# Group norm of a scan-attention layer: from TensorE to 32x32 transposes on VectorE

### What does this kernel compute?

```python
h = _layernorm(x, axis=-1) * (1 + ca) + sa
prev = jnp.concatenate([jnp.zeros_like(x[:, :1]), x[:, :-1]], axis=1)
xx = prev - x                                   # x is h here
lin = lambda mix, W: (x + xx * mix) @ W.T
r, alpha, g = sigmoid(lin(x_r, W_r)), sigmoid(lin(x_a, W_a)), sigmoid(lin(x_g, W_g))
decay, k, v = exp(-softplus(lin(x_w, W_w))), tanh(lin(x_k, W_k)), lin(x_v, W_v)
u = alpha * k * v
state = state * decay + u ; mixed = r * state    # a scan over the tokens
m = mixed.reshape(b * n, H, d // H)              # 16 groups of 32 channels
mn = (m - m.mean(-1)) / sqrt(m.var(-1) + 0.00064)
mn = mn * gn_w + gn_b
attn = mn * g @ W_out.T + b_out
x = x + ga * attn                                # then layer norm and the feed-forward part
```

### What does the change do?

The centring matrix, the group-mean matrix, the widening transposes and the Newton root leave the kernel. DVE now transposes each 128x512 chunk of the scan's result in 32x32 blocks, so that the 32 channels of a group lie along the free axis. It sums them, subtracts the mean with a broadcast operand, sums the squares (made by ACT), multiplies by the inverse root (made by POOL with `pow`) and transposes back; ACT applies the affine weights, DVE the gate. `turned` lies under the buffer of `wmod_y`, and `square` and `normed` under `y_hi`. The layer norm of the next block is applied by ACT instead of DVE, except ahead of the first block and of the feed-forward part. The first input of the feed-forward part is made between the pieces of the last block's phase g, from buffers of its own, and its transposes stand ahead of the last block's output projection.

```diff
             def body(i, before, after):
                 first = not before
-                project(i, 0, 0)
-                if before:
-                    variance(i - 1, 1)
-                    center_chunk(i - 1, 3)
-                project(i, 0, 1)
-                if before:
-                    variance(i - 1, 2)
-                project(i, 0, 2)
-                if before:
-                    variance(i - 1, 3)
-                project(i, 0, 3)
-                project(i, 1, 0)
-                project(i, 1, 1)
-                if before:
-                    widen(i - 1, 0)
-                    widen(i - 1, 1)
-                project(i, 1, 2)
-                if before:
-                    widen(i - 1, 2)
-                    widen(i - 1, 3)
-                project(i, 1, 3)
+                for m in range(2):
+                    for k in range(KC):
+                        project(i, m, k)
...
-                project(i, 5, 0)
-                project(i, 5, 1)
-                center_chunk(i, 0, after)
-                project(i, 5, 2)
-                center_chunk(i, 1, after)
-                project(i, 5, 3)
-                variance(i, 0)
-                center_chunk(i, 2)
+                for k in range(KC):
+                    project(i, 5, k)
...
             body(last, True, False)
-            center_chunk(last, 3)
-            for c in range(1, KC):
-                variance(last, c)
-            for c in range(KC):
-                widen(last, c)
-            output(last)
             for c in range(KC):
                 transpose_x(blocks, c)
+            output(last)
...
-            def center_out(i, c):
-                act.wait_ge(center_done, KC * i + c + 1)
-                act.activation(u[:, c, :], center_bank(c), ACT.Copy).then_inc(centered, 1)
-
-            def center_square(i, c):
-
+            def layer_norm(b):
+
+                act.wait_ge(ln_rstd, 2 * (b + 1))
+                for s in range(SUB):
+                    act.activation(xt[:, s, :], xt[:, s, :], ACT.Identity,
+                                   bias=negated[:, s:s + 1], scale=rstd[:, s:s + 1])\
+                       .then_inc(xn_ready, 1)
+
+            def group_square(i, c):
                 act.wait_ge(centered, KC * i + c + 1)
-                if c < 2:
-                    wait(act, wide_done, KC * i)
-                else:
-                    wait(act, o_stored[c % 2], 16 * 2 * i)
-                act.activation(squares[c], u[:, c, :], ACT.Square).then_inc(squared, 1)
-
-            def wide(j, c):
-
-                act.wait_ge(root_step, ROOT_STEPS * (j + 1))
-                act.activation(
-                    wides[c].rearrange("p (s g c) -> p s g c", s=SUB, c=GROUP),
...
+                act.wait_ge(turned_back, KC * j + c + 1)
+                act.activation(normed[:, c, :], normed[:, c, :], ACT.Identity,
+                               bias=gn_wb[:, 1, c:c + 1], scale=gn_wb[:, 0, c:c + 1])\
+                   .then_inc(affine_set, 1)
 
             def y_hi_chunk(j, c):
...
+                    dve.tensor_scalar(xt[:, s, :], xt[:, s, :], less_mean[:, s:s + 1],
+                                      rstd[:, s:s + 1], ALU.add, ALU.mult)\
                        .then_inc(xn_ready, 1)
 
...
-                dve.tensor_copy(y_hi[:, c, :], u[:, c, :]).then_inc(rs_hi_set, 1)
-                dve.wait_ge(rs_hi_set, KC * i + c + 1)
-                dve.tensor_tensor(y_lo[:, c, :], u[:, c, :], y_hi[:, c, :].bitcast(F32),
-                                  ALU.subtract).then_inc(rs_lo_set, 1)
-
-            def group_root(j):
-                dve.wait_ge(var_done, KC * (j + 1))
-                wait(dve, wide_set, KC * j)
-                dve.tensor_scalar(g_var[:], aux(0)[:, 0:SUB * HEADS], GN_EPS, None, ALU.add)\
-                   .then_inc(g_var_set, 1)
-                dve.wait_ge(g_var_set, j + 1)
-                inverse_root(dve, root_step, ROOT_STEPS * j, g_var[:], g_rstd[:],
-                             g_rstd[:].bitcast(I32), g_scratch[:])
-
-            def normalise(j, c):
-
-                dve.wait_ge(wide_done, KC * j + c + 1)
-                dve.scalar_tensor_tensor(u[:, c, :], aux(c + 1), gn_wb[:, 0, c:c + 1], u[:, c, :],
-                                         ALU.mult, ALU.mult).then_inc(normed, 1)
+                dve.transpose(turned[:, c, :], u[:, c, :]).then_inc(blocks_turned, 1)
+
+            def runs(tile, c):
+                return tile[:, c, :].rearrange("p (t e) -> p t e", e=GROUP)
+
+            def wide(tile, c):
+                return tile[:, c, :].unsqueeze(2).broadcast_to([P, RUNS, GROUP])
+
+            def group_sum(i, c):
+                dve.wait_ge(blocks_turned, KC * i + c + 1)
+                dve.tensor_reduce(g_sum[:, c, :], runs(turned, c), AXIS.X, ALU.add)\
+                   .then_inc(summed, 1)
+
+            def group_center(i, c):
+
+                dve.wait_ge(summed, KC * i + c + 1)
+                dve.scalar_tensor_tensor(runs(turned, c), wide(g_sum, c), -1.0 / GROUP,
+                                         runs(turned, c), ALU.mult, ALU.add).then_inc(centered, 1)
+
+            def group_variance(i, c):
+                dve.wait_ge(squared, KC * i + c + 1)
+                dve.tensor_reduce(g_sum[:, c, :], runs(square, c), AXIS.X, ALU.add)\
+                   .then_inc(var_summed, 1)
+
+            def group_scale(j, c):
+                dve.wait_ge(g_rstd_set, KC * j + c + 1)
+                dve.tensor_tensor(runs(turned, c), runs(turned, c), wide(g_rstd, c), ALU.mult)\
+                   .then_inc(scaled, 1)
+
+            def turn_back(j, c):
+                dve.wait_ge(scaled, KC * j + c + 1)
+                dve.transpose(normed[:, c, :], turned[:, c, :]).then_inc(turned_back, 1)
...
-                dve.wait_ge(normed, KC * j + c + 1)
+                dve.wait_ge(affine_set, KC * j + c + 1)
                 dve.wait_ge(act_out, 5 * KC * j + 4 * KC + c + 1)
-                dve.scalar_tensor_tensor(g_sig[:, c, :], u[:, c, :], gn_wb[:, 1, c:c + 1],
-                                         g_sig[:, c, :], ALU.add, ALU.mult).then_inc(gated, 1)
+                dve.tensor_tensor(g_sig[:, c, :], normed[:, c, :], g_sig[:, c, :], ALU.mult)\
+                   .then_inc(gated, 1)
 
...
             def body(i, before, after):
                 first, j = not before, i - 1
                 piece(i, 4)
+                if before:
+                    turn(j, 3)
+                    group_sum(j, 3)
                 piece(i, 5)
+                if before:
+                    group_center(j, 3)
+                    group_variance(j, 0)
                 piece(i, 6)
                 if before:
-                    group_root(j)
+                    group_variance(j, 1)
+                    group_variance(j, 2)
                 piece(i, 7)
+                if before:
+                    group_variance(j, 3)
+                    group_scale(j, 0)
+                else:
+                    split_lo(2)
+                for c in range(KC):
+                    piece(i, 8 + c)
+                    if before:
+                        turn_back(j, c)
+                        if c < KC - 1:
+                            group_scale(j, c + 1)
+                        else:
+                            gate_y(j, 0)
                 if first:
-                    split_lo(2)
-                piece(i, 8)
-                piece(i, 9)
-                if before:
-                    normalise(j, 0)
-                    gate_y(j, 0)
-                    normalise(j, 1)
-                    gate_y(j, 1)
-                piece(i, 10)
-                if before:
-                    normalise(j, 2)
-                    gate_y(j, 2)
-                    normalise(j, 3)
-                    gate_y(j, 3)
-                    y_lo_chunk(j, 0)
-                    y_lo_chunk(j, 1)
-                piece(i, 11)
-                if before:
-                    y_lo_chunk(j, 2)
-                    y_lo_chunk(j, 3)
-                else:
                     dve.wait_ge(gate_rows_done, 1)
                     dve.wait_ge(bias_in, 16)
                     gate_out(dve, gate, gate_raw, bias[:], mod_rows[0], gate_step, 0)
+                piece(i, 12)
+                if before:
+                    gate_y(j, 1)
+                    gate_y(j, 2)
+                piece(i, 13)
+                if before:
+                    gate_y(j, 3)
+                    y_lo_chunk(j, 0)
+                piece(i, 14)
+                if before:
+                    y_lo_chunk(j, 1)
+                    y_lo_chunk(j, 2)
+                piece(i, 15)
+                if before:
+                    y_lo_chunk(j, 3)
                 if after:
                     dve.wait_ge(x_in, 16 * (i + 2))
-                for n in range(12, 16):
-                    piece(i, n)
-                    if after:
-                        layer_norm_stats(i + 1, n - 12)
-                if after:
```

(263 more changed lines are left out.)

26 lines of the change are left out of this document (5 added, 21 removed).

### What did one profiled run look like?

One profiled execution on the slowest core, in us unless ns is written; L12 is line 12 of the kernel. 1 busy time (PEld: TensorE's weight loads), 2 busy tenths in 40 slices (PEclk: granted clock), 3 DMA queues, 4 the chain that ended last, 5 costly groups with the idle time before them and its releaser, 6 DMA issues.

```text
span 2888.3 us, 37555 instructions
## 1 busy us (share of the span) xinstructions
PE 2838.5 (98%) x12992; PEld 2334.4 (81%) x12992; DVE 1716.4 (59%) x2917; ACT 1108.9 (38%) x1827; POOL 447.1 (15%) x308
## 2 busy tenths in 40 slices
PE   7999999999999999999899999999999999999998
PEld 4688888888888888888778888888888888888887
DVE  6787877777777777777674343543434534345441
ACT  5565666665666666566331111111111111111111
POOL 2100000000000000000042222222222222222221
PEclk9999999999999999999899999999999999999999
DMA  6000000000000000000241001110011110111100
GB/s 221 15 30 26 18 15 29 29 29 29 15 15 29 29 29 29 15 18 26 106 147 44 17 27 44 44 44 30 13 44 44 44 44 0 44 44 44 44 15 15
DMA packets 55825, 111.06 MB, mean 38 GB/s; under 512 B 3432, under 2 KB 3816, under 8 KB 55280
## 3 DMA queue, kind: packets, MB, share of 16 engines
q1 hardware_dynamic: 55792, 110.63, 11.0%
HBM read 77.05 MB, written 33.57 MB: 38 GB/s over the span
## 4 chain that ended last, share of the span: by engine, by line
PE 49%; DVE 1%; issue 0%
PE f_ps L61 16%; PE f_ps L63 16%; PE f_ps L62 16%; PE f_ps L1281 1%; DVE h_lo L1417 0%; DVE xn L1434 0%; DVE x2t L1438 0%; DVE xn L1429 0%; DVE w_hi L1469 0%; DVE h_hi L1415 0%
## 5 line engine op out<-in xcount | busy, mean ns | idle before, releaser
L1351 ACT ACTIVATE hid<-f_ps,b 128x512 f32<-128x512 f32 x256 | 176.6, 690 | 1186.6 <-PE f_ps L63 1181.8
L61 PE MATMUL ps<-in_hi,w_hi 128*128 128x512 f32 x1536 | 611.4, 398 | 12.1 <-ACT u L660 4.6
L63 PE MATMUL ps<-in_hi,w_lo 128*128 128x512 f32 x1536 | 600.5, 391 | 0.0
L62 PE MATMUL ps<-in_lo,w_hi 128*128 128x512 f32 x1536 | 600.0, 391 | 0.0
L1424 DVE CAST hid_hi<-hid 128x512 fp32r<-128x512 f32 x256 | 110.0, 430 | 773.7 <-PE f_ps L63 759.3
L1485 POOL TENSOR_TENSOR hid_lo<-hid,hid_hi 128x512 fp32r<-128x512 f32 x256 | 381.8, 1491 | 992.4 <-DVE hid_hi L1424 992.4
L873 DVE TENSOR_TENSOR in_lo<-mixed_in,in_hi 128x512 fp32r<-128x512 f32 x384 | 278.8, 726 | 281.8 <-ACT in_hi L630 281.7
L61 PE MATMUL f_ps<-h_hi,w_hi 128*128 128x512 f32 x1024 | 400.6, 391 | 5.8 <-DVE h_lo L1417 5.8
L61 PE MATMUL f_ps<-w_hi,hid_hi 128*128 128x512 f32 x1024 | 404.3, 395 | 0.0
L63 PE MATMUL f_ps<-h_hi,w_lo 128*128 128x512 f32 x1024 | 399.9, 391 | 0.0
L62 PE MATMUL f_ps<-h_lo,w_hi 128*128 128x512 f32 x1024 | 399.8, 390 | 0.0
(11 more groups left out here) (120 smaller groups left out, 3175.2 us busy)
## 6 DMA issues: line engine op xcount, KB each, us to landing
xt<-in_x SPq DMA_DIRECT2D x17, 1024.0 KB, 5.3
o<-o_stage SPq DMA_DIRECT2D x64, 256.0 KB, 2.0
x2t<-in_x SPq DMA_DIRECT2D x16, 1024.0 KB, 5.3
xn<-o SPq DMA_DIRECT2D x16, 1024.0 KB, 6.2
out<-x2t SPq DMA_DIRECT2D x15, 1024.0 KB, 8.1
wmod_y<-in_wmod SPq DMA_DIRECT2D x4, 1024.0 KB, 10.0
w_raw<-in_W SPq DMA_DIRECT2D x1, 4096.0 KB, 13.7
w_raw<-in_W SPq DMA_DIRECT2D x4, 1024.0 KB, 16.2
```

What stands on the lines that cost most here:

```text
L61: pe.matmul(acc, a_hi, b_hi, start=first, stop=False)
L62: pe.matmul(acc, a_hi, b_lo, start=False, stop=False)
L63: return pe.matmul(acc, a_lo, b_hi, start=False, stop=last)
L1351: act.activation(hid[:, j % 2], up_bank[j % 2], ACT.Relu, bias=b1[:, j:j + 1])\
```

### How long did it take before?

| | before |
|---|---|
| median of three runs | 2891.19 us (2890.73 to 2891.88) |
| the profiled execution | 2890.44 us, its span 2888.3 us |
| TensorE (PE) busy | 2838.5 us, 98% of the span |
| VectorE (DVE) busy | 1716.4 us, 59% |
| ScalarE (ACT) busy | 1108.9 us, 38% |
| GpSimd (POOL) busy | 447.1 us, 15% |

### What was predicted before the run?

The prediction took TensorE to bound the attention blocks: 2891 us, less 112 us of work leaving TensorE, plus 10 us of new stalls, with about nothing for the attention's end, gave about 2790 us, range 2772 to 2835.

### What happened to the run time?

Change in run time: +2.0%.

The changed kernel takes 2949.22 us (2947.76 to 2949.5) against 2891.38 us beside it: a ratio of 1.0199, 95% interval 1.0181 to 1.0217. It is slower by 58 us, where 2790 us was forecast.

What follows compares the result with a forecast made beforehand.

Steps and rivals of the forecast that it cites:

- That TensorE bounds the blocks and loses 7.2 us of work in each: Attention blocks: TensorE, busy 199.4 of 200 us, sheds 7.2 us a block, 108 to 115 us over 15 to 16 blocks.
- That a pass of VectorE over a chunk costs about 0.69 us, the 32x32 transpose and the reduction too: Group norm on VectorE: six passes over each of 64 chunks, 0.69 or 0.75 us each, some 267 us added.
- That VectorE would be tight at 88% but below TensorE: Attention blocks: VectorE rises some 4.5 us to 69 to 70 us in a block of about 79.
- That new stalls would cost 5 to 15 us in all: Attention, mostly pieces 4 to 15: new stalls and short waits between dependent passes add 5 to 15 us.
- the forecast's own sum: Whole kernel: 2891 less 112 us of TensorE work plus 10 us of stalls, about 2790 us.
- the 10 us: Term in the whole kernel's sum for new stalls and short waits, given as 5 to 15 us.
- That the end of the attention would cost about nothing: After the last block's pieces: a DVE, ACT and POOL chain loses matmul steps, gains passes, about nothing net.
- The bad case named, VectorE passes at half the rate giving 2940 us: Blocks: passes at 1.3 us put VectorE at some 85 us, 89 with waits, about 2940 us; chance of slower 0.06.

### Why was the prediction wrong?

The kernel became 58 us slower because TensorE, relieved of 7 to 8 us of work a block, was given 10.6 us a block of waits and slow matmuls, and 20 us more at the end of the attention. The main cause is the layer norm's new place on ScalarE ahead of the output copies: moving two of those copies ahead of it, and nothing else, took the changed kernel from 2949.2 to 2851.7 us, which is faster than the kernel before (2891 us); putting the layer norm back on VectorE gave 2853.6 us.

- **That TensorE bounds the blocks and loses 7.2 us of work in each: right.** With the two ordering costs removed (two output copies ahead of the layer norm, and the power on POOL, the GpSimd engine, replaced by a multiplication, which leaves out the inverse root) a block takes 79.0 us where it took 86.0 us before the change, with some 0.9 us of one wait still in it.
- **That a pass of VectorE over a chunk costs about 0.69 us, the 32x32 transpose and the reduction too: right.** They took 0.70 and 0.68 us. The Trainium skill's page "Vector Engine (DVE) Microarchitecture Reference", section 3.8, says that the transpose array is pipelined for one element per cycle and lane; the trace agrees, since a transpose of 128x512 takes 0.70 us and a plain pass 0.68 us. The Trainium skill's page "VectorE: DVE Perf Modes", Rules for kernel authors, calls `tensor_reduce` the slowest VectorE operation; here in float32 the measurement differs, 0.68 us being a plain pass as well.
- **That VectorE would be tight at 88% but below TensorE: right, and it was the wrong thing to watch.** It is busy 918 us of the 1200 from 200 to 1400 us, 68 us a block where 69 to 70 were forecast. With one of its passes cut from 512 to 32 columns the time fell by 3.4 us only. With the layer norm back on it, 1.9 us a block, the kernel took 2853.6 us, 2 us more than with the copies moved ahead.
- **That new stalls would cost 5 to 15 us in all: this step failed.** They cost 10.6 us in every steady block, about 150 us in all. With that in place of the 10 us, and 20 us for the end of the attention, the forecast's own sum comes to 2891 - 112 + 150 + 20 = 2949 us, about what was measured. The term was sized by how full each engine is, and what decides is the order in which an engine meets its waits. About 7 us come from ScalarE: the moments of the layer norm are now made later, POOL needs 2.3 us for the inverse root and the negated mean, ScalarE stands 4.2 us for them and works 2.9 us on the layer norm, and the two banks that hold TensorE's output projection stay full until ScalarE copies them out. TensorE idles 4.5 us and then runs some ten matmuls at 0.43 us instead of 0.23 us. The other 3.8 us are three waits for ScalarE to empty a projection bank; two of the three come from POOL's power, 3.17 us for 128x16, behind which VectorE stands 1.56 us three times a block. With that power alone replaced by a multiplication the kernel took 2886.9 us, and those two waits were gone. The cause of the third, 0.7 us, stays open.
- **That the end of the attention would cost about nothing: this failed too, by 20 us.** From the last projection to the first feed-forward matmul it is 57.2 us where it was 37.6 us. The group norm there is now a chain of passes on VectorE with ScalarE and POOL between them: TensorE idles 26.5 us, then 4 us of transposes and a 3.8 us wait stand ahead of the output projection. POOL's powers are 5.7 us of the long wait (20.8 us with multiplications in their place). How much of the rest is the new order of the feed-forward input and how much the passes themselves was not tried.
- **The bad case named, VectorE passes at half the rate giving 2940 us: near in time, wrong in cause.** The passes ran at the full rate, 0.68 to 0.70 us each, and the time came from waits of TensorE.

The two ordering costs aren't quite independent: removed alone they gave 97.5 and 62.4 us, together 143.9 us, which is 2805.3 us. That last kernel is no gain to be had as it stands, since it leaves out the inverse root; with the copies moved alone nothing is left out.

### What carries over to other kernels?

When work moves from the engine that bounds a kernel to engines with slack, look for each moved operation at what it waits for and what stands behind it in its engine's order; busy shares did not show it here. A copy that frees a bank for the bounding engine was better placed ahead of an operation that waits for a slow third engine. Where such a move comes out slower, try the order of a few instructions before giving up the move: here two copies ahead of a layer norm turned 2% slower into 1.3% faster.

### What did the runs show that was not expected?

POOL's `pow` grows with the columns at once: 1.01 us for 128x4 and 3.17 us for 128x16 in one trace, some 0.18 us a column between the two, where a multiplication or addition of 128x16 takes 0.3 to 0.5 us. Single spans on POOL are rough: the multiplication of 128x4 behind the layer norm's `pow` took 1.21 us inside the blocks and 0.20 us in the tail. A chain on POOL of multiply, add and power repeats every 4.2 us in the blocks and every 3.8 us or less in the tail. There nothing else hides it, and VectorE's last two scaling passes wait 2.35 us each for it. And a gap of 4.5 us in TensorE's work cost another 2.3 us behind it, as the matmuls that follow start 0.43 us apart for about 4 us.
